# Statistics of the second layernorm from a bf16 copy, and the next chunk's layernorm applied before the broadcast

## What was changed

The statistics of the second layernorm are taken with the first one's functions: ScalarE casts each half of `xp_sb` to bf16, VectorE squares the bf16 copy, and both sums are matmuls of bf16 with `ones_bf`. Before, the sum was of `xp_sb` itself in float32, and VectorE squared the float32 values. Second, `front_b`, which applies the first layernorm to the next chunk, is issued at the end of the iteration before, after `b1_phase_a`, and no longer after `b1_bcast` at the start of the iteration; for chunk 1 it is issued before the loop.

```diff
-    def sq_half(xbuf, half):
-        a, b = half * (KF // 2) * C, (half + 1) * (KF // 2) * C
-        xv = xbuf[:, half * (KF // 2):(half + 1) * (KF // 2), :]
-        xf = xbuf[:].rearrange("p k t -> p (k t)")[:, a:b]
-        S.op("vector", lambda E, xf=xf, a=a, b=b: E.tensor_tensor(
-            xsq_fl[:, a:b], xf, xf, ALU.mult),
-            reads=[xv], writes=[xsq_fl[:, a:b]])
...
     def b1_phase_a(c):
-        for k in range(KF):
-            S.op("tensor", lambda E, k=k: E.matmul(
-                PC[0:1, 0:C], ones_c[:], xp_sb[:, k, :],
-                start=(k == 0), stop=(k == KF - 1)),
-                reads=[ones_c[:], xp_sb[:, k, :]], writes=[PC[0:1, 0:C]])
-        for k in range(KF):
-            S.op("tensor", lambda E, k=k: E.matmul(
-                PC[0:1, C:2 * C], ones_bf[:], xsq_sb[:, k, :],
-                start=(k == 0), stop=(k == KF - 1)),
-                reads=[ones_bf[:], xsq_sb[:, k, :]], writes=[PC[0:1, C:2 * C]])
-        ln_stats_rows(rows_b, combined=True)
+        ln_stats(rows_b, combined=True)
...
         if NRUN > 1:
             front_a(1)
+            front_b(1)
         for c in range(NRUN):
             if c + 1 < NRUN:
                 qk_pre(c + 1)
             if KLVL >= 5 and c > 0:
                 b1_bcast(c - 1)
-            if c + 1 < NRUN:
-                front_b(c + 1)
             preload(c + 2)
             retention_phase(c)
...
             ggt_proj_phase(
-                c, post_wave=(lambda w: sq_half(xp_sb, w)) if KLVL >= 5 else None)
+                c, post_wave=(lambda w: ln_cast_half(xp_sb, w)) if KLVL >= 5 else None)
             if KLVL >= 5:
                 b1_phase_a(c)
+            if c + 2 < NRUN:
+                front_b(c + 2)
```

## What the kernel has to compute

```python
x = x + attn(layernorm(x))     # retention, 8 heads, with decay
x = x + ffn(layernorm(x))      # expert chosen once per sequence

# attn
q, k = rotary(h @ Wq), rotary(h @ Wk)          # 1024 wide
v, gate = h @ Wv, silu(h @ Wg)                 # 2048 wide
out = (q @ k.T * decay_mask / sqrt(128)) @ v   # per head
proj_out = (gate * groupnorm(out)) @ W_proj

# ffn
z = layernorm(x) * ln_g + ln_b
probs = softmax(batchnorm(mean(z, axis=1)) @ Wr + br)
idx = argmax(probs)
y = (relu(z @ W_down[idx] + b_down[idx]) @ W_up[idx] + b_up[idx]) * probs[idx]
```

## The kernel as it stood

| | us |
|---|---|
| median of 3 runs | 3203.32 (3194.65 to 3212.68) |
| the profiled execution | 3210.74 |
| its span on the slowest core (core 0) | 3209.2 |
| spans of the eight cores | 3173.9 to 3209.2 |
| TensorE matmuls busy on core 0 | 1732.3 (54%) |
| VectorE busy | 1251.7 (39%) |
| ScalarE busy | 613.5 (19%) |
| GpSimd busy | 207.7 (6%) |

### One profiled run, no edit

One profiled execution on the slowest core, in us unless ns is written; L12 is line 12 of the kernel. 1 busy time (PEld: TensorE's weight loads), 2 busy tenths in 40 slices (PEclk: granted clock), 3 DMA queues, 4 the chain that ended last, 5 costly groups with the idle time before them and its releaser, 6 DMA issues.

```text
span 3209.2 us, 29170 instructions; the slowest of 8 cores (3173.9 to 3209.2 us)
## 1 busy us (share of the span) xinstructions
PE 1732.3 (54%) x8238; PEld 855.8 (27%) x8302; DVE 1251.7 (39%) x2293; ACT 613.5 (19%) x1164; POOL 207.7 (6%) x336
## 2 busy tenths in 40 slices
PE   0065555565655656655656566565656565653233
PEld 0022322223232323232232223232322223232121
DVE  1014335262615253442626261534435262615433
ACT  0012212121222222121211122121212121220000
POOL 0100000000000000000000000000000000000100
PEclk6587777786877778776767777687767786866555
DMA  7873343444443534433344534253343444432476
GB/s 133 110 215 119 104 147 113 170 138 171 138 171 106 177 105 157 145 111 143 121 171 138 170 131 162 94 168 140 119 145 107 167 138 144 138 118 86 137 243 216
DMA packets 156948, 459.27 MB, mean 143 GB/s; under 512 B 14197, under 2 KB 26486, under 8 KB 146294
## 3 DMA queue, kind: packets, MB, share of 16 engines
q1 hardware_dynamic: 110262, 277.02, 26.4%
q0 software_dynamic: 37312, 113.26, 13.1%
q10 hardware_dynamic: 9216, 67.11, 5.4%
HBM read 432.17 MB, written 58.72 MB: 153 GB/s over the span
## 4 chain that ended last, share of the span: by engine, by line
PE 37%; DVE 19%; DMA 15%; ACT 14%; issue 10%; POOL 2%; DVEq 1%; ACTq 1%; SPq 0%; POOLq 0%
DMA wp<-wproj_bf 6%; PE PA L580 6%; DMA wqkvg_bf<-wqkvg 4%; PE PA L514 4%; PE PB L514 4%; PE PA L767 3%; PE PB L767 3%; PE PC L792 3%; PE PC L580 3%; PE PD L580 2%; DMA outT<-out_sb 2%; ACT v_sb L590 2%; DVE gst L705 2%; DVE gst L702 2%; POOL xp_sb L781 2%
## 5 line engine op out<-in xcount | busy, mean ns | idle before, releaser
L580 PE MATMUL PA<-wnb,lnx_sb 128*128 128x512 bf16 x1007 | 337.6, 419 | 50.4 <-ACT v_sb L590 27.8
L580 PE MATMUL PC<-wnb,lnx_sb 128*128 128x512 bf16 x497 | 206.3, 415 | 235.4 <-ACT v_sb L590 210.2
L767 PE MATMUL PA<-ggT_sb,wp 128*128 128x256 bf16 x1024 | 241.9, 326 | 129.2 <-DMA wp<-wproj_bf 102.0
L514 PE MATMUL PA<-wnb,lnx_sb 128*128 128x512 bf16 x496 | 172.4, 430 | 167.5 <-DMA wnb<-wqkvg_bf 149.5
L767 PE MATMUL PB<-ggT_sb,wp 128*128 128x256 bf16 x1024 | 243.2, 327 | 25.4 <-ACT pe_sc L778 25.4
L383 DVE TENSOR_TENSOR ao_sb<-xp_sb 128x1024 bf16<-128x1024 f32 x32 | 39.2, 1226 | 513.2 <-POOL xp_sb L781 513.2
L580 PE MATMUL PD<-wnb,lnx_sb 128*128 128x512 bf16 x511 | 213.2, 417 | 17.6 <-ACT v_sb L590 6.2
L514 PE MATMUL PB<-wnb,lnx_sb 128*128 128x512 bf16 x497 | 171.3, 428 | 4.2 <-ACT qbf L525 2.7
L461 POOL DMA_DIRECT2D wnb<-wqkvg_bf x128 | 69.9, 546 | 1516.8 <-PE PB L514 1049.9
L767 PEld LDWEIGHTS PA<-ggT_sb,wp 128*128 128x128 bf16 x1024 | 108.5, 115 | 194.2 <-issue 167.0
L580 PEld LDWEIGHTS PA<-wnb,lnx_sb 128*128 128x128 bf16 x1024 | 102.6, 104 | 201.4 <-issue 116.7
(11 more groups left out here) (220 smaller groups left out, 2735.6 us busy)
## 6 DMA issues: line engine op xcount, KB each, us to landing
wnb<-wqkvg_bf SPq DMA_DIRECT2D x256, 512.0 KB, 5.5
wp<-wproj_bf SPq DMA_DIRECT2D x256, 512.0 KB, 6.1
wnb<-wqkvg_bf POOLq DMA_DIRECT2D x128, 512.0 KB, 4.9
x<-xt ACTq DMA_DIRECT2D x16, 1024.0 KB, 4.9
tab<-tabs ACTq DMA_DIRECT2D x16, 1024.0 KB, 6.9
xp<-xp_sb ACTq DMA_DIRECT2D x16, 1024.0 KB, 7.8
x<-xp POOLq DMA_DIRECT2D x16, 1024.0 KB, 9.1
outT<-out_sb ACTq DMA_DIRECT2D x16, 1024.0 KB, 4.9
```

Source lines behind the costliest of these rows:

```text
L514: S.op("tensor", lambda E, m=m, nbo=nbo, k=k, P=P, wb=wb: E.matmul(P[:, nbo * 512:(nbo + 1) * 512], lnx_sb[:, k, m * 128:(m + 1) * 128], w ...
L580: S.op("tensor", lambda E, m=m, k=k, P=P, wb=wb: E.matmul(P, lnx_sb[:, k, m * 128:(m + 1) * 128], wb[:, k % 4, :], start=(k == 0), stop=(k ...
L767: S.op("tensor", lambda E, vtp=vtp, sub=sub, vt=vt, f=f, P=P, fo=fo: E.matmul(P[:, fo:fo + C], wp_sb[vtp % 4][:, sub, f * 128:(f + 1) * 12 ...
```

## Forecast, written ahead of the run

The prediction took the serial junction between one chunk's output projection and the next one's retention as part of the chain that sets the end. Savings of 35 and 44 us sum to -79 us, giving 3124 us, between 3085 and 3165.

## Timing with the edit

Change in run time: -2.7%.

| | before | after |
|---|---|---|
| median of 8 runs each, us | 3203.31 (3194.65 to 3212.68) | 3116.93 (3111.88 to 3124.72) |
| ratio, 95% interval | | 0.9733 [0.9717, 0.9749] |
| profiled execution / its span, us | 3210.74 / 3209.2 | 3116.39 / 3114.8 |
| spans of the cores, us | 3173.9 to 3209.2 | 3094.1 to 3114.8 |

A forecast was written before the change was run, and what follows sets the result against it.

The forecast's parts named there:

- Term one: Junction before the statistics copy: one cast and sixteen bf16 matmuls replace float32 sums, saving 2.2 us, 16 times, 35 us.
- Term two: Broadcast matmul to score eviction: next chunk's layernorm application goes first, 8.45 to about 5.3 us, 14 junctions, 44 us.
- The way to be slower that was named: q and k projection: clock stays low, 45 matmuls per chunk lose 0.21 us each, about 142 us, 3266 us; slower 0.03.
- The brake that was named: Projection weight transfers, already at a DMA share of 0.88: part of the gain turns into waits for them; no size given.

## Review

### Why the prediction was right

The forecast was 3124 us, 79 less than before; measured were 3116.93, 86.4 less.

**The main cause.** The change made the time shorter because it shortened two pieces of a serial junction that every one of the 16 chunks passes, between its output projection and the next retention. On core 3 the piece from the residual's last add to the statistics copy (ScalarE's read of the row sums) fell from 7.10 to 4.95 us, 16 times: 34 us. The piece from the broadcast matmul to the first score eviction (VectorE's first read of the attention scores) fell from 8.45 to 4.96 us, 14 times: 49 us. Together that is 83 us; the span of core 3 fell by 81.1 us (3195.9 to 3114.8), and the rest of an iteration stayed at 150.9 us there, so nothing was given back. Over all eight cores the two pieces give 31 and 49 us, 80 in all, and the mean span fell by 90.6 us (3193.5 to 3102.9). Of the difference, 11 us come from the rest of the iteration, 151.2 to 150.4 us; the forecast left that part unchanged, and no run gives a reason for it.

**Term one, the statistics (forecast 2.2 us per chunk, measured 2.15 on core 3 and 1.95 over all cores).** The forecast took the length of the new piece from the first layernorm of the kernel before, which did the same work on another buffer: 4.8 us from its last cast to the end of its sixteen bf16 matmuls, and the copied work took 4.95 from the last add. It was also right to take less than the 2.8 us that the junction it read would have given: on core 0 the float32 version took 6.0 to 7.9 us from junction to junction, and the one it read, 7.80, was the second longest of sixteen. The step from 2.8 to 2.2 itself was an estimate with no second junction beside it; that it came so close is in part luck. What made the old piece long was the float32 matmuls: with the casts and bf16 squares kept but the row sums in float32 again, the piece was back at 7.09 us and the kernel took 3148 us, as with the move alone (3149 us). The cheaper square gave nothing: VectorE squared a float32 half in 1.23 us before and a bf16 half in 0.69 after, and both fit inside the matmuls' time. The Trainium skill (VectorE: DVE Perf Modes, The perf-mode tier table) gives tensor_tensor twice the rate in bf16. The trace agrees if a fixed part is taken off both: the float32 passes of 2.29 us for 2048 columns and 1.23 for 1024 leave 0.17 us as an estimate of it, and then 1.06 stand against 0.52.

**Term two, the move (forecast 3.1 us per chunk, measured 3.49).** With the move alone the kernel took 3149 us (ratio 0.9866) and the piece 4.96 us, with or without the new statistics. The mechanism was as forecast: VectorE was waiting 2.29 us for the broadcast and 1.02 us for the layernorm's matmul while its own two passes stood behind them, although the layernorm's rows had been done since before the output projection (at 1424.36 us on core 0 before, where the broadcast began at 1475.74). Of the 3.49 us, 2.38 come from the order on VectorE: with its copy put back ahead of the passes the piece was 7.34 us and the kernel took 3156 us. The other 1.11 us come from the matmul, which now runs while ScalarE and VectorE work on the statistics rows. The forecast was 0.4 us short. It took 5.3 us for the new piece, three full durations (2.3 + 2.3 + 0.7), while in the trace these operations start 2.37, 2.20 and 0.60 us apart, 5.17 in all, and the first of them starts 0.21 us ahead of the broadcast matmul, where the piece begins.

**The way to be slower that was named: a lower TensorE clock in the q and k projection.** It did not come. On core 3 the stretch from the retention's first matmul with v to the first eviction of q, which holds the q projection, took 25.1 us before and 25.0 after in the mean, at a mean granted clock of 0.76 and 0.75 of full speed, and the one from there to the first eviction of v, which holds the k projection, 29.4 and 29.2, at 0.80 and 0.83.

**The brake that was named: weight transfers of the output projection.** If it exists, it is small. TensorE's waits for these weights sum to 98.0 us per core before and 104.3 after (means of eight cores). These 6 us are hardly clear of the spread, 88.2 to 105.5 from core to core before, and the rest of the iteration, which holds these waits, didn't grow. On the slowest core of the kernel after the row reads (matmul group: busy us, mean ns, idle before and its releasers):

```profile
L759 PE MATMUL PA<-ggT_sb,wp 128*128 128x256 bf16 x1024 | 238.4, 321 | 141.8 <-DMA wp<-wproj_bf 116.7 <-DVE ggT_sb L318 17.0 <-ACT pe_sc L770 7.5
```

That is 116.7 us on core 3, where the kernel before had 97.4; on core 0 it went only from 102.0 to 103.4.

### What to carry to other kernels

Where a stage passes its engines in single file, read it from the timeline, piece by piece, and multiply by the number of passes: at 6% to 54% busy per engine the totals said nothing, and the two pieces gave 80 of the 90.6 us by which the cores' mean span fell. Look there for work that is ready but stands behind a wait in program order, as the layernorm's matmul and two passes did, and put it ahead of the instruction that waits. When the same work is done elsewhere in the kernel in another form, its rows can price the change: here they gave the new statistics 4.8 us where 4.95 were measured, while the sum of three single durations missed by 0.4 us.

### What the runs showed of the hardware that was not expected

The float32 matmuls cost much more than their count tells. Eight of them held TensorE for 6.34 us (1461.83 to 1468.17) at a mean granted clock of 0.53, where eight bf16 ones of the same shape start 1.66 us ahead of the next eight (1422.86 to 1424.52) at 0.50: 3.8 times. Windows of the kernel before and of the kernel after (stretch and its length, then busy us and instructions of PE, PEld, DVE, ACT and POOL, granted clock as a share of full speed, DMA share, GB/s):

```profile
1461.83:1468.17 6.34, 6.34 (x16) 1.94 (x17) 1.18 (x1) 0.00 (x0) 0.00 (x0) 0.53 0.86 355
```
```profile
1421.60:1426.50 4.90, 3.64 (x17) 2.04 (x17) 0.69 (x1) 1.06 (x1) 0.00 (x0) 0.50 1.00 352
```

The trace lists each float32 matmul as two instructions (x16 for eight). While the granted clock was 0.50, these started 0.427 us apart, 0.85 us for a matmul, and the bf16 ones 0.213 us apart, so at one clock it is four times. The Trainium skill (FP8 and Floating Point Precision, TensorE Precision Notes) gives true float32 four passes through the array. The trace agrees.

The sums also show why the old piece varied and the new one hardly does. Within the float32 sums the granted clock rises from its lower level, 0.50 or 1.2 GHz, to 2.4 GHz, earlier in some junctions than in others. Windows of the run with float32 sums in the changed kernel, whose sums began at 1447.46:

```profile
1447.30:1449.00 1.70, 1.54 (x4) 0.50 (x5) 0.37 (x1) 1.06 (x1) 0.01 (x1) 0.56 1.02 419
1449.00:1450.60 1.60, 1.60 (x5) 0.51 (x4) 0.32 (x1) 0.00 (x0) 0.00 (x0) 0.50 1.07 417
1450.60:1452.20 1.60, 1.60 (x8) 0.58 (x7) 0.00 (x0) 0.00 (x0) 0.00 (x0) 0.90 1.04 407
1452.20:1453.80 1.60, 1.60 (x12) 0.96 (x11) 0.00 (x0) 0.07 (x1) 0.00 (x0) 1.00 0.99 415
```

In the kernel before, the sums that began at 1461.83 were still at the lower level after 4.8 us:

```profile
1465.00:1466.60 1.60, 1.60 (x5) 0.51 (x4) 0.00 (x0) 0.00 (x0) 0.00 (x0) 0.50 0.99 417
1466.60:1468.20 1.60, 1.60 (x7) 0.48 (x6) 0.00 (x0) 0.00 (x0) 0.00 (x0) 0.64 0.35 146
```

The first junction's sums took 5.30 us, this one's 6.52. The bf16 sums of the junction shown, which follow a stretch of 5.07 us with no matmul, were over at 0.50, and their piece was 4.95 to 4.97 us in 13 of the 14 junctions of core 3 (4.78 in the other). The Trainium skill (TensorE: Matmul & The Clock Gate, What's actually happening) says that the throttled clock is the default and activity releases it, which agrees with these rows. In the junction shown the new sums gain nothing from the higher level and are still the shorter ones.
